# Attention on Trainium2: exps of two heads in one instruction, fewer halved score copies, and V of two images moved behind the first score pieces

**Profile.** The page is one execution under the profiler, slowest core; times in us unless marked ns, Lnnn a source line. Parts: engine busy times, 40 slices in busy tenths (PEclk is TensorE's granted clock), DMA queues, the critical chain, the costliest instruction groups (busy, mean ns, idle before and its releaser), DMA issues.

```text
span 404.3 us, 10542 instructions
## 1 busy us (share of the span) xinstructions
PE 362.2 (90%) x4462; PEld 264.8 (66%) x4462; DVE 203.8 (50%) x497; ACT 164.3 (41%) x360; POOL 98.1 (24%) x180
## 2 busy tenths in 40 slices
PE   6998799889887799999899699888988879999996
PEld 3476677577764449869567577666765437976666
DVE  6245677567835301326852768666856220151362
ACT  2194275536634640130158066544644462031220
POOL 2402248422232063000040408722333012000000
PEclk9899999999999999999999999999999999999999
DMA  7970000000030111100201000000000000000002
GB/s 228 333 178 7 3 3 5 2 5 4 3 108 0 29 24 75 58 0 2 79 2 29 1 4 2 5 4 2 5 2 2 1 2 0 2 0 0 2 1 78
DMA packets 8432, 13.03 MB, mean 32 GB/s; under 512 B 3041, under 2 KB 5922, under 8 KB 8386
## 3 DMA queue, kind: packets, MB, share of 16 engines
q1 hardware_dynamic: 8386, 12.37, 9.9%
HBM read 10.94 MB, written 0.79 MB: 29 GB/s over the span
## 4 chain that ended last, share of the span: by engine, by line
PE 70%; issue 7%; DVE 7%; ACT 7%; DMA 3%; SPq 3%; POOL 2%; DVEq 0%; POOLq 0%
PE banks L821 12%; PE banks L801 8%; PE banks L911 8%; PE banks L890 7%; PE banks L834 5%; PE banks L690 3%; PE banks L762 3%; PE banks L719 2%; SPq L580 2%; DMA attention_arena<-negmaxT 2%; PE banks L1071 2%; PE banks L1000 2%; PE banks L1010 2%; PE banks L924 2%; ACT arena L1156 1%
## 5 line engine op out<-in xcount | busy, mean ns | idle before, releaser
L1156 ACT ACTIVATE arena<-banks 128x392 f32<-128x392 f32 (+2 forms) x144 | 61.2, 497 | 75.4 <-PE banks L821 75.4
L641 POOL TENSOR_TENSOR attention_arena<-o_and_sums,inverse_sums 128x196 f32<-128x196 f32 (+2 forms) x36 | 19.8, 550 | 97.8 <-DVE inverse_sums L1358 97.8
L890 PE MATMUL banks<-yT,fc 128*128 128x512 f32 (+1 forms) x96 | 34.0, 612 | 5.7 <-ACT yT L1096 5.7
L821 PE MATMUL banks<-attention_arena 32*128 32x196 f32 x384 | 27.4, 346 | 8.9 <-DMA attention_arena<-negmaxT 4.7
L801 PE MATMUL banks<-attention_arena 32*128 32x196 f32 x384 | 27.7, 351 | 6.8 <-DVE negmax L1332 1.9
L834 PE MATMUL banks<-arena,v_and_ones 128*32 128x196 f32 (+2 forms) x672 | 30.9, 308 | 2.8 <-ACT arena L1156 2.7
L911 PEld LDWEIGHTS banks<-fc,arena 128*128 128x128 f32 x192 | 31.1, 190 | 1.5 <-ACT arena L1180 1.5
L911 PE MATMUL banks<-fc,arena 128*128 128x192 f32 x192 | 31.7, 327 | 0.0
L1324 DVE TENSOR_REDUCE negmax<-banks 128x2 f32<-128x392 f32 x38 | 21.5, 566 | 16.2 <-PE banks L801 16.1
L1381 DVE TENSOR_TENSOR x_tok<-banks,x_plus_bias 128x384 f32<-128x384 f32 x8 | 4.5, 557 | 48.3 <-PE banks L911 48.3
L890 PEld LDWEIGHTS banks<-yT,fc 128*128 128x128 f32 (+1 forms) x96 | 12.6, 187 | 23.6 <-issue 14.5
(11 more groups left out here) (160 smaller groups left out, 673.7 us busy)
## 6 DMA issues: line engine op xcount, KB each, us to landing
fc<-in_fc SPq DMA_DIRECT2D x2, 768.0 KB, 5.5
qkv<-in_qkv SPq DMA_DIRECT2D x2, 576.0 KB, 4.0
fc<-in_fc SPq DMA_DIRECT2D x2, 576.0 KB, 5.7
attention_arena<-negmaxT SPq DMA_DIRECT2D x72, 1.0 KB
rel<-in_rel SPq DMA_DIRECT2D x2, 448.0 KB, 4.7
x_tok<-in_x SPq DMA_DIRECT2D x4, 192.0 KB, 3.2
inverse<-in_inverse SPq DMA_DIRECT2D x1, 768.0 KB
edge_rel<-negmaxT SPq DMA_DIRECT2D x48, 0.5 KB
```

The lines of the kernel that those rows point to most:

```text
L641: pool.tensor_tensor(dst, shape(m.o[:, ring]), shape(m.inverse[:, ring]), ALU.mult).then_inc(s.weighed, 1)
L821: last = mm(m.bank[4 + j][:, cols * tile:cols * (tile + 1)], keys_of(slot, b, j, tile)[with_rel], queries_of(slot, b, j)[with_rel], start= ...
L890: ins = mm(m.bank[j % 8][:, :], wl["fc1"][rows, half, 128 * hid:128 * (hid + 1)], m.yT[rows, half, 512 * g:512 * (g + 1)], start=not short ...
L1156: run(m.probsT[:, n % P_RING, j, 0:cols], m.bank[4 + j][:, 0:cols], ACT.Exp).then_inc(s.probs, 1)
```

**Timings so far.**

- median time: 408.08 us (407.15 to 409.02, 2 runs)
- profiled execution, own time: 406.25 us
- its span: 404.3 us
- granted TensorE clock: 0.996
- TensorE busy (matmul): 362.2 us, 90%
- VectorE busy: 203.8 us, 50%
- ScalarE busy: 164.3 us, 41%
- exps of the attention, 144 instructions: 61.2 us busy, 497 ns each
- score copies by ScalarE, 38 instructions: 19.0 us busy, 501 ns each

**Reference program.**

```python
xw = xp.reshape(B, nh, WS, nw, WS, C).transpose(0, 1, 3, 2, 4, 5).reshape(B * nh * nw, WS, WS, C)
qkv = xw.reshape(Bw, N, C) @ qkv_w + qkv_b              # N = 14*14
q, k, v = (qkv[0], qkv[1], qkv[2])                      # per head, 16 channels
attn = jnp.einsum('bhnd,bhmd->bhnm', q * scale, k)
rel_h = jnp.einsum('bnhwc,hkc->bnhwk', rq, Rh)
rel_w = jnp.einsum('bnhwc,wkc->bnhwk', rq, Rw)
attn = attn + rel_h + rel_w                             # broadcast over keys
attn = softmax(attn, axis=-1)
out = jnp.einsum('bhnm,bhmd->bhnd', attn, v)
out = out.transpose(0, 2, 1, 3).reshape(Bw, WS, WS, C) @ proj_w + proj_b
x = shortcut + out
```

**Modification.** The exp now covers two heads (two banks) in one instruction, and the semaphore that counts exps counts pairs. Only the second piece of a window is still copied in half by ScalarE; of a first piece VectorE reads all four banks. Four pieces instead of five are scored ahead of the loop, in banks 0, 4, 4, 0, and the fifth follows the first turn. V of images 2 and 3 is computed after the first two pieces, in banks 2 and 3. Two of the four transfers of the first group's maxima are issued by ScalarE instead of SyncE.

```diff
--- before.py
+++ after.py
@@ -182,12 +182,13 @@
 
 
 PROJ = [("c", chunk, part, "dve" if chunk else "act") for part in range(2) for chunk in range(CHUNKS)]
-PROJ += [("v", n, 0, "act") for n in range(IMAGES)] + [("v_edge", n, 0, "act") for n in range(2)]
+PROJ += [("v", n, 0, "act") for n in range(2)] + [("v_edge", n, 0, "act") for n in range(2)]
 PROJ += [("rel_w", n, 0, "act") for n in range(SIDE // 2)] + [("rel_h", n, 0, "dve") for n in range(SIDE // 2)]
+PROJ += [("v", n, 0, "act") for n in range(2, IMAGES)]
 
 
 def job_bank(j):
-    return (4 + j) % 8
+    return PROJ[j][1] if PROJ[j][0] == "v" and PROJ[j][1] >= 2 else (4 + j) % 8
 
 
 def taken_out(j):
@@ -231,22 +232,23 @@
 
 
 PIECES = [(n, part) for n, (_, b) in enumerate(GROUPS) for part in range(parts(b))]
-FIRST_PIECES = PIECES.index((AHEAD, 0)) + 1
+FIRST_PIECES = PIECES.index((AHEAD, 0))
+FIRST_BANK = (0, 4, 4, 0)
 
 
 def piece_bank(i):
 
-    return 4 * (i % 2) if i < FIRST_PIECES else 0
+    return FIRST_BANK[i] if i < FIRST_PIECES else 0
 
 
 def max_before(i):
 
-    return i - 1 if i < FIRST_PIECES else i
+    return max([k + 1 for k in range(i) if piece_bank(k) == piece_bank(i)], default=0)
 
 
 def halved(i):
 
-    return i >= FIRST_PIECES and GROUPS[PIECES[i][0]][1] < IMAGES
+    return i >= FIRST_PIECES and GROUPS[PIECES[i][0]][1] < IMAGES and PIECES[i][1] == 1
 
 
 def copied(i):
@@ -493,6 +495,16 @@
 
             at = 2 * b + tile if b < IMAGES else TILES + b - IMAGES if tile == 0 else TILES + 2
             return m.v[:, at, 4 * slot + j]
+
+        def max_rows(n, block):
+
+            slot, b = GROUPS[n]
+            lo, src = 32 * block, m.negmaxT[:, n % M_RING, :]
+            if b >= IMAGES:
+                return m.edgeR[MAX_ROW::GROUP, slot, b - IMAGES, lo:lo + 32], src[lo:lo + 4]
+            dst = m.r[MAX_ROW::GROUP, slot, PLACES * b:PLACES * (b + 1)].rearrange("j (a q) -> j a q", a=2)[:, :, lo:lo + 32]
+            src = src[lo:lo + 8]
+            return (dst, src) if block < 3 else (dst[:, 0], src[::2])
 
         def wait_for(eng, st, who, n):
             eng.wait_ge(st.act if who == "act" else st.dve, n)
@@ -566,18 +578,10 @@
                 for j in range(4):
                     sp.dma_start(m.k[GROUP * j:GROUP * j + HD, 1], m.k[GROUP * j + HD:GROUP * (j + 1), 1]).then_inc(s.k_moved, 16)
                 sp.wait_ge(s.edge_inputs, R_EDGES)
-                for n, (slot, b) in enumerate(GROUPS):
+                for n in range(N_GROUPS):
                     sp.wait_ge(s.maxT, n + 1)
-                    for block in range(4):
-                        lo, src = 32 * block, m.negmaxT[:, n % M_RING, :]
-                        if b >= IMAGES:
-                            dst, src = m.edgeR[MAX_ROW::GROUP, slot, b - IMAGES, lo:lo + 32], src[lo:lo + 4]
-                        else:
-                            dst = m.r[MAX_ROW::GROUP, slot, PLACES * b:PLACES * (b + 1)].rearrange("j (a q) -> j a q", a=2)[:, :, lo:lo + 32]
-                            src = src[lo:lo + 8]
-                            if block == 3:
-                                dst, src = dst[:, 0], src[::2]
-                        sp.dma_start(dst, src).then_inc(s.max_rows[n % M_RING], 16)
+                    for block in range(2 if n == 0 else 4):
+                        sp.dma_start(*max_rows(n, block)).then_inc(s.max_rows[n % M_RING], 16)
             out_dram = out.rearrange("b h w c -> b (h w) c").rearrange("b (t p) c -> b p t c", p=128)
             for n, b in enumerate(OUT_ORDER):
                 sp.wait_ge(S3.inv.dve, n + 1)
@@ -727,24 +731,27 @@
                         if short:
                             ins.then_inc(s.proj_in.pe, 1)
 
-            def project_values(l):
+            def project_values(l, image):
 
                 s, wl = A[l], w[l]
-                first = job("v", 0, 0)
-                for j in range(first, first + IMAGES):
-                    bank = open_bank(s, j)
+                first = job("v", image, 0)
+                for j in range(first, first + 2):
+                    if image == 0:
+                        bank = open_bank(s, j)
+                    else:
+                        pe.wait_ge(s.max, 1)
+                        bank = m.bank[job_bank(j)]
                     for tile in range(2):
-                        at = 128 * (2 * (j - first) + tile)
+                        at = PLACES * PROJ[j][1] + 128 * tile
                         mm(bank[:, CH * tile:CH * (tile + 1)], m.yT[:, j % 2, at:at + 128], wl["qkv"][:, j % 2, 2 * CH:3 * CH],
                            start=tile == 0, stop=False, skip_group_check=True)
-                for pair in range(first, first + IMAGES, 2):
-                    for tile in range(2):
-                        for j in (pair, pair + 1):
-                            rows, at = rest_rows(j), 128 * (2 * (j - first) + tile)
-                            ins = mm(m.bank[job_bank(j)][:, CH * tile:CH * (tile + 1)], m.yT[rows, 1 - j % 2, at:at + 128],
-                                     wl["qkv"][rows, 1 - j % 2, 2 * CH:3 * CH], start=False, stop=True, skip_group_check=True)
-                            if tile == 1:
-                                ins.then_inc(s.proj_in.pe, 1)
+                for tile in range(2):
+                    for j in (first, first + 1):
+                        rows, at = rest_rows(j), PLACES * PROJ[j][1] + 128 * tile
+                        ins = mm(m.bank[job_bank(j)][:, CH * tile:CH * (tile + 1)], m.yT[rows, 1 - j % 2, at:at + 128],
+                                 wl["qkv"][rows, 1 - j % 2, 2 * CH:3 * CH], start=False, stop=True, skip_group_check=True)
+                        if tile == 1:
+                            ins.then_inc(s.proj_in.pe, 1)
 
             def relate(l, j):
 
@@ -809,7 +816,7 @@
                 if n == 0:
                     pe.wait_ge(s.max, max(i for i in range(FIRST_PIECES) if piece_bank(i) == 4) + 1)
                 else:
-                    pe.wait_ge(s.probs, 4 * n)
+                    pe.wait_ge(s.probs, 2 * n)
                 if n >= 2:
                     pe.wait_ge(s.pv_out, n - 1)
                 at, landed = max_landed(n)
@@ -827,7 +834,7 @@
 
                 s = A[l]
                 slot, b = GROUPS[n]
-                pe.wait_ge(s.probs, min(4 * (n + 1) + 1, 4 * N_GROUPS))
+                pe.wait_ge(s.probs, min(2 * (n + 1) + 1, 2 * N_GROUPS))
                 cols, tiles = queries(b), key_tiles(b)
                 for tile in range(tiles):
                     for j in range(4):
@@ -848,17 +855,22 @@
                 pe.wait_ge(s.loaded["qkv"], 16)
 
                 project(l, 0, 2 * CHUNKS)
-                project_values(l)
+                project_values(l, 0)
                 project(l, job("v_edge", 0, 0), job("v_edge", 1, 0) + 1)
-                for j in range(job("rel_w", 0, 0), len(PROJ)):
+                for j in range(job("rel_w", 0, 0), job("v", 2, 0)):
                     relate(l, j)
-                for i in range(FIRST_PIECES):
-                    score(l, i)
+                score(l, 0)
+                score(l, 1)
+                project_values(l, 2)
+                score(l, 2)
+                wait_for(pe, s.proj_in, *taken_out(job("v", 3, 0)))
+                score(l, 3)
 
                 pe.wait_ge(v_ones_set, 2)
-                wait_for(pe, s.proj_in, *taken_out(job("v_edge", 1, 0)))
                 for n in range(N_GROUPS):
                     turn(l, n)
+                    if n == 0:
+                        score(l, FIRST_PIECES)
                     if n + AHEAD < N_GROUPS:
                         score(l, PIECES.index((n + AHEAD, parts(GROUPS[n + AHEAD][1]) - 1)))
                     if n > 0:
@@ -1108,6 +1120,11 @@
                 for j, (kind, g, part, who) in enumerate(PROJ):
                     if who != "act":
                         continue
+                    if (kind, g) == ("v", 2):
+                        act.wait_ge(s.edge_inputs, R_EDGES)
+                        act.wait_ge(s.maxT, 1)
+                        for block in range(2, 4):
+                            act.dma_start(*max_rows(0, block)).then_inc(s.max_rows[0], 16)
                     act.wait_ge(s.proj_in.pe, produced(j))
                     bank = m.bank[job_bank(j)]
                     if kind == "c":
@@ -1152,16 +1169,14 @@
                     if n >= P_RING:
                         act.wait_ge(s.pv, 4 * (n - P_RING + 1))
                     cols = queries(b) * key_tiles(b)
-                    for j in range(4):
-                        run(m.probsT[:, n % P_RING, j, 0:cols], m.bank[4 + j][:, 0:cols], ACT.Exp).then_inc(s.probs, 1)
-                        if j == 1 and n + AHEAD < N_GROUPS:
+                    for j in range(0, 4, 2):
+                        run(m.probsT[:, n % P_RING, j:j + 2, 0:cols], m.banks[:, 4 + j:6 + j, 0:cols], ACT.Exp).then_inc(s.probs, 1)
+                        if j == 0 and n + AHEAD < N_GROUPS:
```

(4 more changed lines are left out.)

**After the run.** New time over old: 1.014, so slower.

| | before | after |
|---|---|---|
| median time | 407.01 us (10 runs) | 412.04 us (11 runs, 410.58 to 416.12) |
| ratio after / before | | 1.014 (1.0098 to 1.0181) |
| span of the profiled execution | 404.3 us | 409.5 us |
| granted TensorE clock in it | 0.996 | 0.987 |

A forecast was written before the change was run, and what follows sets the result against it. TensorE's chain was to bind the steady window groups at 4.11 to 4.18 us in place of ScalarE's. 408.1 + 0.5 + 1.2 + 1.1 - 0.3 = 410.6, set to 409.2 us for a faster TensorE restart; range 405.0 to 412.5.

The forecast's parts named there:

- V off the way to the first score, -1.4 us: Ahead of each attention loop, V of two images leaves the way; relative terms wait for VectorE until about 212.0, not 213.5: -1.4 us.
- First turn 0.55 us earlier through the split transfers: Opening of each layer: the first turn, which waited 1.65 us for the max rows, comes 0.55 us earlier.
- One piece fewer ahead, +1.8 us for the period of the first turn: Opening of each layer: scoring one piece fewer ahead of the loop costs the first turn's period 1.8 us.
- the opening's balance: V's move, the earlier first turn and one piece fewer ahead, summed: -0.15 us per layer, -0.3 together.
- Steady groups +0.03 us each, +0.5 in all: Some 16 window groups: weighing waits for the paired exp, TensorE's chain becomes 4.11 to 4.18 us and binds: +0.5 us.
- Edge groups +0.1 us each through the later weighing, +0.6 a layer: Edge groups of the attention loops: weighing waits for the merged exps, about 0.1 us lost each, +1.2 us in the kernel.
- Last groups of a layer, with nothing to score, +0.28 us each: Last two groups of each layer: with nothing to score, each loses 0.28 us to the later weighing, +1.1 us in the kernel.
- The sum: Whole kernel: 408.1 plus 0.5 (window), 1.2 (edge), 1.1 (last groups), minus 0.3 (opening) gives 410.6 us.
- the 1.4 us taken off it: Whole kernel: forecast set at 409.2 us instead of the summed 410.6, since TensorE may restart faster than its rows show.

**Why the prediction was wrong in size.**

**Main cause.** The kernel became 5.0 us slower for two reasons. About 2.7 us is schedule, counted in the traces; the runs at equal clock give 2.7 to 3.3, with a standard error of 0.5. Of this 1.5 us is the opening of the two attention layers: with only four score pieces ahead of the first turn, three instead of two run behind it through one set of banks, and TensorE idles 1.14 and 0.79 us for VectorE's maxima (layer two) where it had waited once, 0.87 us. With V put back ahead of the opening both waits stood and the second turn still came 12.00 us after the first score. The time from first score to second turn grew from 10.63 to 12.53 us, more than the 1.36 us that moving V had won ahead of it. Another 1.3 us are exposed waits for the merged exps at the end of the layers. The rest, some 2 us, goes with TensorE's granted clock, on average 0.987 in the changed kernel and 0.995 in the one before (0.993 with all its runs counted). What lowered the clock stays open.

**V off the way to the first score, -1.4 us: right.** Measured -1.36 in both layers. With V put back ahead of the relative terms, its matmuls pair by pair, the first score came 1.75 us later and the layer took 1.2 us longer; 0.39 us of both is the pairwise order.

**First turn 0.55 us earlier through the split transfers: the step that failed.** Counted from the first score it came 0.12 us earlier in layer two and 0.19 us later in layer one. The split transfers do what was forecast: with V ahead of the opening the first turn came 6.10 us after the first score, against 6.75 before. But V placed between the second and third piece takes 2.35 us (229.84 to 232.19 in layer two), after 0.51 us of waiting for the first maxima, and the third piece's maxima end at 234.25, 6.53 us after the first score, when the rows, issued at the same times as with V ahead, should have landed. In layer one ScalarE spent 1.94 us issuing its two transfers (1.12 in layer two); its V copies began late, and the fourth piece waited 0.85 us for them.

**One piece fewer ahead, +1.8 us for the period of the first turn: right, 0.2 to 0.3 low.** The first period went from 3.88 to 5.90 us in layer two, and from 3.89 to 6.02 in layer one. Together with the step above the opening's balance, forecast at -0.15 us a layer, measured +0.54 and +0.96: 1.5 us in all, 1.8 above the forecast.

**Steady groups +0.03 us each, +0.5 in all: the mechanism right, the rise absent.** ScalarE's chain shrank, TensorE's grew to match through the later weighing (0.88 us after the exp began instead of 0.55), and the period stayed at 4.10 us, because the exps began 1.65 us after the turn and not the 1.73 that the sum carried over. The merged exp takes 0.82 us instead of the estimated 0.79. ScalarE's 11.6 us less of busy time buys nothing. Two exps of 392 columns took 0.89 us one behind the other, 0.12 less than twice the 0.506 of one, so they overlap; merged they take 0.82, and merging saves 0.07. The ScalarE page of the Trainium skill (ScalarE: Activation LUTs, What ACT_TABLE_LOAD costs) says that back-to-back ACTIVATEs overlap by about 93 ns; the 0.12 us of this trace agrees in size.

**Edge groups +0.1 us each through the later weighing, +0.6 a layer: wrong.** In four of the six the weighing was not later: it began 0.76 to 0.90 us after the exps before and 0.78 to 0.89 after, since TensorE is busy until then with the next edge group's scores. In the other two, with a window group's scores ahead of it, it went from 0.50 and 0.54 to 0.78 and 0.86 us, and one period grew by 0.2 us. The six periods together changed by +0.22 us in layer one and -0.17 in layer two. With the window groups, a layer changed by -0.28 us from the second turn to turn 17 in layer two and, apart from the half clock, by +0.17 in layer one, where +0.85 had been summed.

**Last groups of a layer, with nothing to score, +0.28 us each: right.** Measured +0.33 and +0.32 at both places in both layers, and gone when the exps were made single again. With only the exps merged the kernel took 0.37% longer (0.01 to 0.72%).

**The sum, right by luck, and the 1.4 us taken off it.** The terms added up to +2.5 us, and the traces show +2.7 of schedule. That is luck: the opening came 1.8 us dearer than forecast, and the steady and edge groups together, forecast at +1.7 and measured at -0.1, came 1.8 us cheaper. From this sum 1.4 us were then taken off because TensorE might restart faster than its rows show. No row spoke for that size, and the schedule did not give it back. With these 1.4 us and the clock below, some 2, most of the distance between +1.1 and +5.0 is named.

**The clock: missing from the sum.** No term of the forecast held it. In the changed kernel's profile three stretches ran at half clock, at 47.5, 129.4 and 143.0 us, and cost 1.37, 1.69 and 1.40 us. What brings them is not settled. Kernels with the changed opening were granted 0.988, kernels with the old one 0.994; removing the copies alone did not lower it (0.996). TensorE was 2.04 us busy in the 4.0 us before the first stretch, but idle time there is not enough by itself: before the second turn of layer two the same 4.0 us held 2.07 us of work, with V ahead of the opening they held 2.07 in layer one, and both went on at full clock. The other two stretches lie at fc1, which the change does not touch; in the 4.0 us before them TensorE was busy 1.72 and 2.44 us, and in the same places of the kernel before, 1.77 and 2.40, with full clock behind. Filling three idle stretches of the opening with useless matmuls removed the first in the profile but not the one near 130 us, and the time did not fall (412.8 us). The Trainium skill (TensorE: Matmul & The Clock Gate, Part 1) says that the gate follows how busy TensorE was recently and that its phase varies from run to run. The spread of 0.979 to 0.996 over the 12 runs of one kernel fits that; that idle time in the opening is the cause is argued, not shown.

**What to carry to other kernels.**

A merged instruction saves its fixed cost only if its engine's chain ends last; here it also delayed the consumer that used to start on the first half, so look at who waits for the first piece before joining two. When work is pushed into a wait, count what must still happen behind it: the hole left by the DMA was filled with V, but the piece that had hidden in it came out behind the turn at 2 us a layer. A sum that comes out right can hold two wrong terms; compare each term with its own stretch of the trace. Leave some width in a forecast for the granted clock wherever a change adds idle time to the matmul engine, and compare runs at equal clock before reading a difference of half a per cent, with an eye on the matmuls at the start, whose slow time the mean clock left out in one execution here.

**What the runs showed of the hardware.**

An exp of two PSUM banks at once (128x784) takes 0.82 us, and no cost shows for crossing from bank to bank: a copy of 392 columns over two banks takes 0.50, an exp of 392 within one bank 0.51. VectorE's maximum over four banks takes 0.97 us; in halves it takes 0.57 for two banks and 0.56 for ScalarE's copy of the others, and dropping the halves of first pieces left the time as it was (ratio 0.9975, 0.9936 to 1.0014). Two DMAs issued by ScalarE took 1.12 us in one layer and 1.94 us in the other, where the first of them alone took 1.38; SyncE's issues of the same transfers in the kernel before took 0.51 to 0.63 us each. The changed kernel on one core was granted between 0.979 and 0.996 of TensorE's clock from run to run, and over all kernels each 0.01 went with 2.8 us of 407 (3.4 with every run counted). In one execution the first projection ran its matmuls in 5.04 instead of 2.84 us while its clock row read 1.00.
